# State-space block: the first half batch is prepared through eight PSUM banks, with three of its convolutions on VectorE and the layer norm's statistics of the later rows taken inside the loop

**Trace summary.** The page is one execution under the profiler, slowest core; times in us unless marked ns, Lnnn a source line. Parts: engine busy times, 40 slices in busy tenths (PEclk is TensorE's granted clock), DMA queues, the critical chain, the costliest instruction groups (busy, mean ns, idle before and its releaser), DMA issues. The chain is left out here.

```text
span 4083.5 us, 43481 instructions
## 1 busy us (share of the span) xinstructions
PE 3507.6 (86%) x14538; PEld 2188.6 (54%) x14538; DVE 2677.4 (66%) x4056; ACT 1964.8 (48%) x3036; POOL 2294.7 (56%) x1270
## 2 busy tenths in 40 slices
PE   6999999962999977888888888888888867299998
PEld 3555555531666643555555555555555555156665
DVE  5555555367721116888999999898889996764111
ACT  3333333250321116777777777777777765122111
POOL 1111111001655415999999999999999991055543
PEclk8999999985999988889999999999899978699999
DMA  1000010061334340000000000000000005134443
GB/s 66 31 31 31 31 36 31 21 214 16 97 105 129 101 141 11 6 16 16 2 15 16 16 16 16 16 16 16 16 11 6 11 11 164 61 76 109 115 114 69
DMA packets 194655, 206.56 MB, mean 51 GB/s; under 512 B 34848, under 2 KB 181152, under 8 KB 194480
## 3 DMA queue, kind: packets, MB, share of 16 engines
q1 hardware_dynamic: 165808, 169.73, 13.1%
q0 software_dynamic: 28672, 34.63, 4.8%
HBM read 152.93 MB, written 51.38 MB: 50 GB/s over the span
## 5 line engine op out<-in xcount | busy, mean ns | idle before, releaser
L1459 POOL TENSOR_TENSOR b_hc<-b_du,b_b_all 128x1024 f32<-128x1024 f32 x512 | 1197.9, 2370 | 56.9 <-PE b_ps_y L1772 41.6
L1604 ACT ACTIVATE b_ps_a<-b_delta,b_a_log 128x512 f32<-128x512 f32 x1024 | 687.6, 690 | 254.7 <-DVE b_hc L1878 251.2
L1878 DVE TENSOR_TENSOR_SCAN b_hc<-b_ps_a,b_carry,b_hc 128x512 f32<-128x512 f32 x512 | 622.6, 1264 | 52.9 <-ACT b_ps_a L1604 48.0
L1878 DVE TENSOR_TENSOR_SCAN b_hc<-b_ps_a,b_hc 128x512 f32<-128x512 f32 x512 | 606.9, 1213 | 64.9 <-ACT b_ps_a L1604 56.7
L1772 PEld LDWEIGHTS b_ps_y<-b_ident,b_hc 128*128 128x128 f32 x4096 | 517.7, 150 | 174.0 <-issue 71.3
L1772 PE MATMUL b_ps_y<-b_ident,b_hc 128*128 128x128 f32 x4096 | 577.8, 288 | 23.6 <-POOL b_hc L1469 23.5
L1893 DVE TENSOR_TENSOR b_hc<-b_hc,b_ps_c 128x1024 f32<-128x1024 f32 x352 | 421.9, 1199 | 44.5 <-PE b_ps_c L1779 43.7
L231 POOL TENSOR_TENSOR a_sq<-a_hs 128x1024 f32<-128x1024 f32 x16 | 30.9, 1932 | 673.0 <-DVE a_hs L506 673.0
L1469 POOL TENSOR_TENSOR b_hc<-b_hc,b_c_some 128x1024 f32<-128x1024 f32 x160 | 378.9, 2368 | 41.0 <-DVE b_carry L1884 36.2
L370 PE MATMUL a_ring<-a_h,a_w_mlp 128*128 128x512 f32 x768 | 344.4, 596 | 5.7 <-DVE a_h L477 5.7
L846 ACT ACTIVATE f_hid<-f_ring,f_b 128x512 f32<-128x512 f32 x128 | 87.9, 687 | 349.5 <-PE f_ring L937 349.5
(11 more groups left out here) (396 smaller groups left out, 5767.7 us busy)
## 6 DMA issues: line engine op xcount, KB each, us to landing
f_w<-in_f_w SPq DMA_DIRECT2D x32, 1024.0 KB, 7.5
g_w<-in_f_w SPq DMA_DIRECT2D x32, 1024.0 KB, 7.6
a_xt<-in_x SPq DMA_DIRECT2D x16, 512.0 KB, 3.3
a_xr<-in_x SPq DMA_DIRECT2D x16, 512.0 KB, 4.4
x<-a_yt SPq DMA_DIRECT2D x16, 512.0 KB, 3.2
f_xt<-x SPq DMA_DIRECT2D x16, 512.0 KB, 4.7
rows_tab<-f_xn SPq DMA_DIRECT2D x16, 512.0 KB, 3.1
b_xt<-x SPq DMA_DIRECT2D x16, 512.0 KB, 3.8
```

Of the source, the lines that this page charges most:

```text
L1459: eng.tensor_tensor(hc[:, u % RING], du[:, Hu % 2, 2 * i:2 * i + 2], b_all[:, n].unsqueeze(1).broadcast_to([P, 2, CH]), ALU.mult).then_inc ...
L1604: eng.activation(ps_a[:, q % BANKS], delta[:, H % 2, 2 * i + j], ACT.Exp, scale=a_log[:, 2 * i + j, n:n + 1]).then_inc(a_ready, 1)
L1878: eng.tensor_tensor_scan(h, ps_a[:, (2 * m + j) % BANKS], h, first, ALU.mult, ALU.add).then_inc(scanned, 1)
```

**Old kernel.**

| | before |
|---|---|
| time, median of 3 runs | 4085.45 us (4085.1 to 4089.49) |
| profiled execution | 4085.27 us, span 4083.5 us |
| busy share of the span | PE 86%, VectorE 66%, GpSimd 56%, ScalarE 48% |
| first transfer of the state-space block | issued at 1499.11 us |
| first product for the loop on GpSimd | starts at 1586.66 us |
| first scan on VectorE | starts at 1589.04 us |

**Task.**

```python
def _L0_attn_b_ref(x, W_in, conv_w, conv_b, W_x, W_dt, b_dt, A_log, D, W_out):
    x_in, res = jnp.split(x @ W_in, 2, axis=-1)
    x_conv = silu(_causal_dw_conv(x_in, conv_w, conv_b))          # 4 taps along the sequence
    dt, Bm, Cm = jnp.split(x_conv @ W_x, [DT_RANK, DT_RANK + N_STATE], axis=-1)
    delta = jax.nn.softplus(dt @ W_dt + b_dt)
    A = -jnp.exp(A_log)
    # h = exp(delta*A) * h + delta*B*u along the sequence, for 16 states; y = sum over states of h*C
    y = _selective_scan(x_conv, delta, A, Bm, Cm, D)              # + u*D
    return y * silu(res) @ W_out

x = x + _L0_attn_b_ref(_layernorm(x, axis=-1), ...)               # x: 8 x 1024 x 256, f32
```

**Modification.** The preparation of the first half batch is written anew. TensorE first runs 24 matmuls on zeros. Half of the first rows are normalised on VectorE. The four projections go to four banks that the loop will use later. Three convolutions run as four multiply-adds each on VectorE, the fourth stays on TensorE and needs only `diagonals(0)`. delta is worked out in four banks at once, with its relu on VectorE, and its first half gets its own softplus. The gates and two of the C rows move behind steps 0 and 1 of the loop (`FIRST_LATE`). VectorE makes the diagonals earlier, and waits for each weight alone. The statistics of half batches 2 to 15 move into VectorE's steps 1 to 14, one half batch per step, with their sums behind step 15 and the shift behind step 20. No `hc` buffer holds such rows any more. Only the core of the diff is shown.

```diff
+    FIRST_LATE = {0: (("c", 1), ("c", 2), ("gate", 0), ("gate", 1)), 1: (("gate", 2), ("gate", 3))}
...
+        by_bank = [ps_a[:, 0], ps_a[:, 1], ps_a[:, 2], ps_c[:, :]]
+        wide_y = ps_y[:, :, :].rearrange("p (a b) d -> p a (b d)", a=2)
+        first_delta_bank = [wide_y[:, 0], wide_y[:, 1], ps_c[:, :], ps_a[:, 2]]
...
         @block.sync
...
             eng.dma_start(xt[:, :, :], x_rows[0]).then_inc(x_loaded, 16)
...
+            eng.dma_start(taps[:, :, :], w["b_taps"].rearrange("(k p) n -> p k n", p=P)).then_inc(taps_in, 16)
+            eng.dma_start(tab[:, :, :], w["b_tab"]).then_inc(taps_in, 16)
+            eng.dma_start(w_in[:, :, :], w["b_in"].rearrange("(k p) n -> p k n", p=P)).then_inc(proj_in, 16)
+            eng.dma_start(a_log[:, :, :], w["b_a_log"].rearrange("(k p) n -> p k n", p=P)).then_inc(weights_in, 16)
...
+            eng.wait_ge(first_turn, KD)
             eng.dma_start(xt[:, :, :], x_rows[1]).then_inc(x_loaded, 16)
-            eng.wait_ge(stats_ready, 2)
+            for n in range(ROOMS):
+                eng.dma_start(room[n], x_rows[2 + n]).then_inc(x_seen[n // 4], 16)
+            eng.dma_start(w_out[:, :, :], w["b_out"].rearrange("(k p) n -> p k n", p=P)).then_inc(out_in, 16)
+            eng.wait_ge(stats_ready, 3)
...
-            softplus(0, 0)
-            times_x(0, 0)
-            softplus(0, 1)
-            eng.wait_ge(stats_ready, 2)
             for m in range(-2, LAST + 2):
...
+                if H == 0 and s == 1:
+                    softplus(0, 1)
...
-            norm_scale(0, FIRST_ROWS)
+            norm_scale(0, NORM_ROWS[0])
             norm_rows(0)
...
+            eng.activation(u_cols[:, 0], wide_y[:, 0], ACT.Copy).then_inc(first_u, 1)
             eng.wait_ge(weights_in, 16 * NW)
...
+            eng.preload_act_table_set("silu_and_others")
+            for n, k in enumerate(PROJECTED):
+                eng.wait_ge(first_project, n + 1)
+                eng.activation(xin[:, k, PAD:PAD + CH], by_bank[n], ACT.Copy).then_inc(first_xin, 1)
...
+            for n, k in enumerate(BY_DVE):
+                eng.wait_ge(conv_dve, n + 1)
+                eng.activation(xc[:, 0, k], xc[:, 0, k], ACT.Silu).then_inc(first_xc, 1)
...
+            eng.activation(xc[:, 0, 0], wide_y[:, 0], ACT.Silu, bias=tab[:, 0, 0:1]).then_inc(xc_ready, 1)
...
+            wait_filled(eng, 0, "xdbl", 0)
+            eng.activation(xd[3 * BC:XD, :], side[3 * BC:XD, bank_of(0, "xdbl", 0)], ACT.Copy).then_inc(dt_ready, 1)
+            norm_scale(1, NORM_ROWS[1])
+            for k in (0, 1):
+                first_abs_of(k)
+            eng.wait_ge(first_abs, 2)
+            eng.activation(soft[:, 0:2], soft[:, 0:2], ACT.Exp, scale=-1.0).then_inc(first_exp, 1)
+            eng.wait_ge(first_exp, 1)
+            eng.activation(soft[:, 0:2], soft[:, 0:2], ACT.Ln, bias=one[:, 0:1]).then_inc(first_soft, 1)
+            for k in (2, 3):
+                first_abs_of(k)
+            for k in (0, 1):
+                read_out(0, "b", k)
...
+            eng.wait_ge(first_relu, KI)
+            for q in range(3):
+                decay(q)
+            for k in (2, 3):
+                read_out(0, "b", k)
+            soft_exps(0)
+            soft_logs(0)
+            for k in (4, 5):
+                read_out(0, "b", k)
+            read_out(0, "c", 0)
             for m in range(LAST + STEPS):
                 H, s = divmod(m, STEPS)
...
+                if m == 0:
+                    times_d(0)
+                    norm_rows(1)
+                for name, k in FIRST_LATE.get(m, ()):
+                    read_out(0, name, k)
+                if m == 18:
+                    norm_scale(2, NORM_ROWS[2])
...
+            eng.wait_ge(warm_set, 1)
+            for n in range(WARM):
+                eng.matmul(ps_a[:, 2], parts[:, 0, 0:P], parts[:, 0], start=True, stop=True)
+            eng.wait_ge(rows_ready, 1)
+            eng.wait_ge(first_rows, 1)
+            for k in range(KD):
+                for t in range(TB):
+                    mm = eng.transpose(wide_y[:, k, t * P:t * P + P], xt[:, t, k * P:k * P + P], ident[:, :])
+                mm.then_inc(first_turn, 1)
+            eng.wait_ge(proj_in, 16)
+            eng.wait_ge(first_u, 1)
+            eng.wait_ge(first_u_dve, 1)
+            for n, k in enumerate(PROJECTED):
+                for kb in range(KD):
+                    mm = eng.matmul(by_bank[n], w_in[:, kb, k * P:k * P + P], u_cols[:, kb], start=kb == 0, stop=kb == KD - 1)
+                mm.then_inc(first_project, 1)
...
+            eng.wait_ge(first_xin, KI)
...
+                mm = eng.matmul(wide_y[:, 0], diag_conv[:, 0, tap], xin[:, 0, tap:tap + CH], start=tap == 0, stop=tap == KC - 1)
+            mm.then_inc(first_conv, 1)
...
+            for n, kb in enumerate(PROJECTED):
+                if kb == 0:
+                    eng.wait_ge(xc_ready, 1)
+                else:
+                    eng.wait_ge(first_xc, n + 1)
+                mm = eng.matmul(side[0:XD, b], w_x[:, kb], xc[:, 0, kb], start=n == 0, stop=n == KI - 1, skip_group_check=True)
+            mm.then_inc(side_done[b], 1)
+            eng.wait_ge(dt_ready, 1)
+            for k in range(KI):
+                eng.matmul(first_delta_bank[k], w_dt[3 * BC:XD, k * P:k * P + P], xd[3 * BC:XD, :],
+                           start=True, stop=True).then_inc(first_delta, 1)
+                if k == 1:
...
+            take_off(0, minus_low, mid_ready, low_left)
+            for k in range(EARLY_B):
+                fill(0, "b", k)
+            fill(0, "c", 0)
+            eng.wait_ge(first_abs, KI)
+            eng.wait_ge(first_relu, KI)
+            spread_c(0)
             for m in range(LAST + STEPS):
...
+                for name, k in FIRST_LATE.get(m, ()):
+                    fill(0, name, k)
...
             norm(0, xt[:, :, :]).then_inc(ln_steps, 1)
-            norm_sums(0, FIRST_ROWS)
-            norm_shift(0, FIRST_ROWS)
...
+            eng.wait_ge(stats_ready, 1)
+            for t in range(TB // 2, TB):
+                ins = eng.tensor_scalar(xt[:, t], xt[:, t], inv[:, t:t + 1], shift[:, t:t + 1], ALU.mult, ALU.add)
...
-            for G in range(1, NH):
-                eng.wait_ge(x_seen, 16 * (NH - 1))
-                last = norm(G, room[G - 1])
-            last.then_inc(ln_steps, 1)
-            norm_sums(1, OTHER_ROWS)
-            norm_shift(1, OTHER_ROWS)
...
+            for n, k in enumerate(BY_DVE):
+                now = xc[:, 0, k]
+                eng.wait_ge(first_xin, n + 1)
+                eng.tensor_scalar(now, xin[:, k, 0:CH], taps[:, k, 0:1], tab[:, 0, k:k + 1], ALU.mult, ALU.add).then_inc(conv_steps, 1)
+                for tap in range(1, KC):
+                    eng.wait_ge(conv_steps, (KC - 1) * n + tap)
+                    eng.scalar_tensor_tensor(now, xin[:, k, tap:tap + CH], taps[:, k, tap:tap + 1], now,
+                                             ALU.mult, ALU.add).then_inc(conv_steps if tap < KC - 1 else conv_dve, 1)
+            eng.wait_ge(x_loaded, 32)
+            norm(1, xt[:, :, :]).then_inc(ln_steps, 1)
+            norm_sums(1, NORM_ROWS[1])
+            part(side_done[bank_of(0, "xdbl", 0)], 1, high_ready)
+            for k in (0, 1):
+                first_relu_of(k)
+            part(mid_left, 1, mid_ready)
+            for k in (2, 3):
+                first_relu_of(k)
+            part(low_left, 1, side_read[bank_of(0, "xdbl", 0)])
+            norm_shift(1, NORM_ROWS[1])
+            eng.wait_ge(first_soft, 1)
+            eng.wait_ge(first_relu, KI)
+            eng.tensor_tensor(delta[:, 0, 0:2], delta[:, 0, 0:2], soft[:, 0:2], ALU.add).then_inc(delta_ready, 1)
+            eng.wait_ge(delta_ready, 1)
+            eng.wait_ge(xc_ready, 1)
+            eng.tensor_tensor(du[:, 0, 0:2], delta[:, 0, 0:2], xc[:, 0, 0:2], ALU.mult).then_inc(du_ready, 1)
...
                     scan(m, 1)
                 if 1 <= m <= LAST and not by_pool(m - 1):
                     times_c(m - 1)
+                if 1 <= m <= ROOMS:
+                    n = m - 1
+                    eng.wait_ge(x_seen[n // 4], 16 * min(4, ROOMS - n // 4 * 4))
+                    norm(m + 1, room[n]).then_inc(room_free if m < ROOMS else ln_steps, 1)
+                if m == ROOMS + 1:
+                    norm_sums(2, NORM_ROWS[2])
+                if m == ROOMS + 6:
+                    norm_shift(2, NORM_ROWS[2])
 
```

More of the change, by code:

```diff
@@ L1225, in state_space_block @@
     NP = len(BY_POOL)
-    FIRST_ROWS, OTHER_ROWS = slice(0, TB), slice(TB, NH * TB)
+    NORM_ROWS = (slice(0, TB), slice(TB, 2 * TB), slice(2 * TB, NH * TB))
+    BY_DVE = (1, 2, 3)
+    PROJECTED = BY_DVE + (0,)
+    WARM = 24
     EARLY_B, EARLY_C = 6, 3
@@ L1237, in state_space_block @@
              29: (("b", 4, 1), ("out", 2, 0)), 30: (("b", 5, 1), ("out", 3, 0)), 31: (("c", 1, 1), ("c", 2, 0))}
[L1238 to L1242, removed]
```

(148 more changed lines are left out.)

9 lines of the change are left out of this document (removed).

**Outcome.** Change in run time: -0.26%.

The kernel after the change took 4076.96 us (median of 11 runs, 4069.53 to 4080.38), the kernel before 4085.1 us beside it (11 runs, 4081.3 to 4089.49). The ratio is 0.9974, with a 95% interval of 0.9966 to 0.9982. The profiled execution of after took 4080.38 us, its span is 4078.6 us.

What follows compares the result with a forecast made beforehand. It took the head as a serial chain counting in full and VectorE as nearly full in the first steps; -56 + 23 + 6 = -27 us gave 4058 us, range 4042 to 4072 us.

Steps and rivals of the forecast that it cites:

- the head counts in full and is a chain, not a full engine: First transfer to first scan, 89.9 us: nothing else runs then, no engine is the limit, items follow through two banks.
- a first scan 56 us earlier: Head of the block: pipelining the chain brings the first scan from 1589 to about 1533 us, a gain of 56 us.
- Four projections: In the new head: one behind the other from about 1510 until 1515 us.
- the stretch from the end of the convolutions to the end of du: In the new head: first half of delta and du done by 1530 us, after convolutions ending at 1520.
- The three convolutions: In the new head: on VectorE, some 2.3 us each, done by 1520 us.
- statistics in the first steps are paid nearly in full, 23 us: First loop steps on busy VectorE: 56 statistics 18.5 us, their sums 3.8 us, with the shift 23 us in all.
- The 6 us for gates, C rows and softplus: First loop steps: standing in ScalarE's and TensorE's order, gates, C rows and second softplus delay decays and C rows, 6 us.
- TensorE's clock in the loop stays as it is: In the loop: the clock was taken as unchanged, with no term in the sum.
- The way the time was to end on the other side: Head still a chain, first scan about 1560 us, early steps stalled 35 us: about 4092 us; slower by over 0.2%: 0.03.

Runs made afterwards that it cites:

- two sets of runs of after: The kernel after the change, unedited, measured twice beside the kernel before: 4076.96 us (11 runs), and later, with a second profile, 4069.55 us (7 runs).

**Why the forecast was too fast.**

The main cause: the shorter head (from the block's first transfer to the first scan) gained 49.4 us, and 36.2 of them were given back in the first half batch of the loop, because the long old head had hidden work that the short new one can't hide. The first half batch went from 108.1 to 144.3 us. With the statistics of the later rows left out it took 120.6 us, with the gates of the first half batch left out 136.8, and with both 113.3. So some 23.7 us are the statistics, 7.5 the gates, and 5.2 the rest.

**The forecast that the head counts in full and is a chain, not a full engine (right).** It went from 89.9 to 40.6 us, and GpSimd's wait for the statistics ahead of its first product is gone.

**The forecast of a first scan 56 us earlier (mechanism right, size off by 6.7 us).** Two terms were too small. Four projections were put at about 5 us; from the first matmul at 1512.30 to the last read-out at 1519.44 they took 7.1 us. The trace of the kernel before had the price, 1.88 us for a projection at a granted clock of 1.00, so 7.5 for four (columns as in rows 1):

```profile
1524.68 1.88 PE L1720 MATMUL b_side<-b_u_cols,b_w_in 128*128 128x512 f32 x4
```

And the stretch from the end of the convolutions to the end of du was put at 10 us and took 15.2 (1523.47 to 1538.64), of which 3.2 us are VectorE's own order: the logarithm for the first half of delta was done at 1532.95, but the add that waits for it started at 1536.15, behind two relus, a copy and the shift of another half batch. The three convolutions took 2.9 us each, not 2.3, but ran beside the projections, so that they ended only 4.0 us behind the last of these, where 5 were forecast.

**The forecast that statistics in the first steps are paid nearly in full, 23 us (right).** VectorE was busy 99.6 us in the first half batch before and 125.0 after, 25.4 more; leaving the statistics out took 23.7 us off that stretch, and the kernel took 4047.6 us in place of 4069.6 to 4077.0. That 23.7 meets 23 so closely is in part luck: some 3 of the 25.4 us are two instructions of the shift that ran slower in the loop than ahead of it, which was not forecast, and 1.7 us filled waits of VectorE, whose idle time was 19.3 us with the statistics and 21.0 without. Put back ahead of the first scan, the same work cost 21.3 us of head and gave back 24.8 us of loop: neither place was free any more.

**The 6 us for gates, C rows and softplus (too small by half).** They cost about 12.7 us: 7.5 for the gates, since leaving them out shrank VectorE's waits for a decay and a C row from 8.67 to 0.79 us, and 5.2 for what remains with both parts left out. Those 5.2 us are waits of VectorE, which was as busy as before the change; waits of 1.85 us for a decay and 1.14 for a C row in the first steps are part of them, and the rest is not traced. In the kernel after, two read-outs of gates that waited 3.19 and 1.12 us for TensorE stood ahead of that decay in ScalarE's order, and VectorE waited 6.05 us for it.

**The forecast that TensorE's clock in the loop stays as it is (not so, but not the main cause of the give-back).** Over the first half batch the granted clock was 0.86 before and 0.79 after. With the gates left out it was 0.80 and the stretch took 136.8 us; with both left out it was 0.81 and the stretch took 113.3. The clock has a small part in what the gates cost: TensorE started the first late gate at 1549.31 us at a granted clock of 0.50 (columns as in rows 3),

```profile
1549.31:1552.50 3.19, 3.19 (x4) 1.51 (x5) 0.50 (x2) 0.43 (x1) 3.19 (x3) 0.50 0.00 0
1552.70:1558.00 5.30, 5.30 (x15) 2.35 (x14) 1.22 (x1) 2.91 (x5) 4.25 (x2) 1.00 0.00 0
```

and its read-out came 3.6 us later, where the next gate, at 1.00, was read out 1.7 us behind it. By these two, an estimate is that 1.9 us of VectorE's wait of 6.05 us for a decay are the clock; no run tried it. The 15 later half batches took 1687.5 us before, 1693.8 in the first profile of after and 1686.9 in the second, while head and first half batch repeat within 0.2 us. The medians of the two sets of runs of after, 4077.0 and 4069.6 us, lie 7.4 us apart; the profiled executions lie 3.9 apart in span, so the later half batches explain that gap only in part.

**The sum.** -56 + 23 + 6 = -27 was forecast; the parts that repeat are -49.4 + 36.2 = -13.2 us, and the measured medians are 8.1 and 15.5 us below before. The step that failed is the size of two terms: the head gained 49.4 us and not 56, and the give-back was 36.2 us and not 29, above all because gates, C rows and softplus cost 12.7 us and not 6. The first set of runs stands some 5 us above -13.2 on top; in its profiled execution the later half batches took 6.3 us more than before, and what its other runs did there is not shown. The way the time was to end on the other side, a head that still runs as a chain and 35 us of stalls, was half true: the give-back was that large, but it was more work of VectorE (25.4 us) than waiting (10.7), and the head was pipelined.

**What to carry to other kernels.**

A long serial head is also a free place for other work, so before it is shortened, list what each engine does in it besides the chain, and ask where each piece will run then; on an engine that the loop waits for, it can cost nearly its full busy time (here 23.7 us for 25.4). Work that goes into the first steps of a loop stands in the order of an engine, so price it by what queues up behind it (here a decay behind two gates), and not by its own duration. Where the later part of a kernel varies by 7 us from run to run, compare the stretches that the change touches in the traces, and not only two medians.

**What the runs showed of the hardware that was not expected.**

Two small VectorE instructions of the shift, on 128x56 elements, took five and twelve times as long inside the loop as ahead of it. VectorE's timeline of the kernel after, at step 20:

```profile
1640.75 1.12 DVE L1935 SCALAR_TENSOR_TENSOR b_inv_sq<-b_mv,b_inv_sq 128x56 f32<-128x56 f32 x1
1641.91 2.25 DVE L1937 TENSOR_SCALAR b_inv_sq<-b_inv_sq 128x56 f32<-128x56 f32 x1
```

GpSimd's timeline of the same time:

```profile
1639.44 4.67 POOL L1471 TENSOR_TENSOR b_hc<-b_du,b_b_all 128x1024 f32<-128x1024 f32 x2 [1.67 <-PE b_ps_y L1835]
```

And VectorE's timeline of the kernel with the statistics ahead of the loop:

```profile
1562.40 0.22 DVE L1934 SCALAR_TENSOR_TENSOR b_inv_sq<-b_mv,b_inv_sq 128x56 f32<-128x56 f32 x1 [0.97 <-ACT b_inv_sq L1617]
1562.66 0.19 DVE L1936 TENSOR_SCALAR b_inv_sq<-b_inv_sq 128x56 f32<-128x56 f32 x1
```

GpSimd's two products end at about 1641.8 and 1644.11 us, and VectorE's two instructions end at 1641.87 and 1644.16, as if each had waited for one; the second profile of the same kernel shows 1.12 and 2.25 us again. The 56 statistics themselves, many of which run beside such products, keep their median of about 0.41 us. The Trainium skill, in SBUF — State Buffer, section Who interferes with whom, says that VectorE and GpSimd share a pair of SBUF ports, held for a whole instruction, and that a VectorE instruction with two inputs in SBUF, or a `tensor_scalar` in a two-port mode, blocks against GpSimd, while one with a single SBUF input outside those modes does not. The trace agrees, with 1.12 and 2.25 us beside GpSimd's products against 0.22 and 0.19 at a time when GpSimd ran none; no run moves the two away from the products inside the loop. The two took about 3 us more here, so it is a small part of the 36.2.
